# State-space stages: the rows of C loaded broadcast from DRAM, their spread by TensorE dropped, a second work bank

**Profiler page.** One profiled execution on the slowest core, in us unless ns is written; L12 is line 12 of the kernel. 1 busy time (PEld: TensorE's weight loads), 2 busy tenths in 40 slices (PEclk: granted clock), 3 DMA queues, 4 the chain that ended last, 5 costly groups with the idle time before them and its releaser, 6 DMA issues. The chain is left out here.

```text
span 5037.9 us, 65548 instructions
## 1 busy us (share of the span) xinstructions
PE 4151.8 (82%) x20362; PEld 2144.7 (43%) x20424; DVE 3450.4 (68%) x9769; ACT 2032.0 (40%) x4211; POOL 1657.0 (33%) x1582
## 2 busy tenths in 40 slices
PE   7999967699988677877887887874599969998699
PEld 2333322255555235555565565552233323332344
DVE  3545543445533469999999999985598968999311
ACT  1333332233312334444444444442366646664333
POOL 1111100023200014444444444430377747776000
PEclk9999976699955777887787887876799989999799
DMA  1000000000000000000000000000122212221000
GB/s 81 1 1 1 1 1 0 0 2 2 2 1 0 5 0 1 1 1 1 1 1 1 1 1 1 1 1 0 38 68 67 68 39 70 68 66 56 0 6 11
DMA packets 42611, 84.04 MB, mean 17 GB/s; under 512 B 4560, under 2 KB 8656, under 8 KB 42064
## 3 DMA queue, kind: packets, MB, share of 16 engines
q1 hardware_dynamic: 42032, 73.68, 4.7%
q10 hardware_dynamic: 288, 6.73, 0.3%
HBM read 77.77 MB, written 2.62 MB: 16 GB/s over the span
## 5 line engine op out<-in xcount | busy, mean ns | idle before, releaser
L841 PE MATMUL bank<-a2kT,a2qx 128*128 128x32 f32 (+37 forms) x1024 | 509.4, 650 | 292.4 <-ACT a2ex L991 292.4
L968 DVE MATCH_REPLACE8 a2rest<-a2top,a2rest 128x40 f32<-128x40 f32 (+49 forms) x1440 | 600.1, 425 | 0.0
L1112 POOL TENSOR_TENSOR a2ex<-a2ex,a2rest 128x512 f32<-128x512 f32 (+5 forms) x264 | 321.8, 1247 | 798.2 <-ACT a2rest L1002 798.2
L964 DVE MAX8 a2top<-a2rest 128x8 f32<-128x40 f32 (+49 forms) x1440 | 520.1, 425 | 0.0
L865 PE MATMUL bank<-a2v,a2et 128*128 128x129 f32 (+10 forms) x2560 | 416.9, 297 | 25.8 <-ACT a2et L1013 25.6
L610 DVE TENSOR_REDUCE a0nmax<-bank 128x1 f32<-128x256 f32 (+3 forms) x512 | 231.3, 487 | 289.8 <-PE bank L528 289.2
L841 PEld LDWEIGHTS bank<-a2kT,a2qx 128*128 128x128 f32 x1024 | 242.7, 294 | 425.2 <-issue 285.1
L1013 ACT ACTIVATE a2et<-bank 128x512 f32<-128x512 f32 (+2 forms) x344 | 186.3, 566 | 528.2 <-PE bank L858 528.2
L865 PEld LDWEIGHTS bank<-a2v,a2et 128*128 128x128 f32 (+10 forms) x2560 | 336.7, 192 | 102.0 <-ACT a2et L1013 48.2
L680 ACT ACTIVATE a0et<-bank 128x256 f32<-128x256 f32 (+3 forms) x512 | 196.0, 434 | 406.6 <-PE bank L534 406.6
L1800 POOL TENSOR_TENSOR mbbu<-mbdtu,mbbs 128x1024 f32<-128x1024 f32 x128 | 299.5, 2353 | 125.7 <-DVE mbhs L1836 101.8
(11 more groups left out here) (465 smaller groups left out, 8525.8 us busy)
## 6 DMA issues: line engine op xcount, KB each, us to landing
mfbs<-mfb_rows SPq DMA_DIRECT2D x128, 256.0 KB, 3.2
mbbs<-mbb_rows SPq DMA_DIRECT2D x128, 256.0 KB, 3.3
wts<-w_dram ACTq DMA_DIRECT2D x1, 5995.0 KB, 19.7
xT<-xT_dram SPq DMA_DIRECT2D x1, 2048.0 KB, 25.5
out_dram<-t8xn SPq DMA_DIRECT2D x8, 256.0 KB, 2.3
cst<-consts_dram SPq DMA_DIRECT2D x1, 986.0 KB, 19.6
mask<-masks_dram SPq DMA_DIRECT2D x1, 804.0 KB, 21.1
f_wi<-ints_dram ACTq DMA_DIRECT2D x1, 576.0 KB, 4.6
```

Of the source, the lines that this page charges most:

```text
L841: pe.matmul(s_ps[k][:, at:at + w], qx[X % 2][:, n, :, :].rearrange("p h q -> p (h q)"), kT[X // NG % 2][:, 0:w], start=True, stop=False, s ...
L964: dve.max(top[p][:, r, n, :], tile_of(rest[p], k, at, i)).then_inc(found, 1)
L968: dve.match_replace(left, top[p][:, r, n, :], left, TAKEN).then_inc(replaced if r < ROUNDS - 1 else taken, 1)
L1112: pool.tensor_tensor(ex[X % 2][:, at], ex[X % 2][:, at], rest[X % 2][:, at], ALU.subtract).then_inc(kept, 1)
```

**Starting point.**

- median of 3 runs: 5047.94 us (5045.17 to 5053.39)
- profiled execution: 5039.65 us, span 5037.9 us
- busy over the span: PE, DVE, ACT, POOL: 4151.8, 3450.4, 2032.0, 1657.0 us
- 4250 to 4600 us, in the backward stage: PE, DVE, ACT, POOL busy: 326.82, 320.99, 220.36, 262.70 of 350 us
- mfhs, mbhs: scans: 256 each, mean 1206 ns
- mfbs, mbbs: B's loads: 128 each, 256 KB, median 3.2 and 3.3 us from issue to landing
- DMA engines busy, 4250 to 4600 us: 0.22, at 68 GB/s

**Reference program.**

```python
xz = x @ W_in.T
xp, z = jnp.split(xz, 2, axis=-1)                    # 256 channels each
xc = silu(depthwise_causal_conv(xp, W_conv, taps=4) + b_conv)
x_dbl = xc @ W_x.T
dt, Bm, Cm = jnp.split(x_dbl, [DT_RANK, DT_RANK + D_STATE], axis=-1)   # 8, 16, 16
dt = jax.nn.softplus(dt @ W_dt.T + b_dt)
A = -jnp.exp(A_log)

def step(h, inp):
    dt_t, u_t, B_t, C_t = inp
    h = h * jnp.exp(dt_t[:, :, None] * A) + (dt_t * u_t)[:, :, None] * B_t[:, None, :]
    y = jnp.einsum('bdn,bn->bd', h, C_t)
    return (h, y)
...
y = (ys.transpose(1, 0, 2) + xc * Dp) * jax.nn.silu(z)
return y @ W_out.T
```

**Patch.** The rows of C are stored to DRAM with those of B (32 rows instead of 16). For each state SyncE issues a second broadcast load, C's row, into a ring of four tiles, behind a wait for the hc of four states before. The selection matrix, the split on GpSimd, the three matmuls per state and their bank go. VectorE's product hc reads C's row from SBUF. The freed bank becomes a second work bank, so that the halves of the projections use different banks.

```diff
             b_loaded = sems(tag, " ".join(f"b_loaded{i}" for i in range(RING)))
+            c_loaded = sems(tag, " ".join(f"c_loaded{i}" for i in range(RING)))
...
-            b_rows = [nc.dram_tensor(tag + f"b_rows{i}", [NS, T], F32, kind="Internal") for i in range(2)]
+            bc_rows = [nc.dram_tensor(tag + f"bc_rows{i}", [2 * NS, T], F32, kind="Internal") for i in range(2)]
...
-                sel = sb(tag + "sel", [NS, NS, P], BF16, c)
...
-                c_left = sb(tag + "c_left", [NS, T], F32, c)
-                cs = [[sb(tag + f"cs{e}_{i}", [NS, T], BF16, c) for i in range(3)] for e in range(2)]
...
                 bs = [sb(tag + f"bs{i}", [P, T], F32, c) for i in range(RING)]
+                cs = [sb(tag + f"cs{i}", [P, T], F32, c) for i in range(RING)]
...
-                da_ps, c_ps, work, y_ps = bank[0:4], bank[4], bank[5], bank[6:8]
+                da_ps, work, y_ps = bank[0:4], bank[4:6], bank[6:8]
...
-                            sp.dma_start(b_rows[p].ap(), xd[p][NS:2 * NS, :]).then_inc(rows_stored, 16)
+                            sp.dma_start(bc_rows[p].ap(), xd[p][0:2 * NS, :]).then_inc(rows_stored, 16)
...
                             for n in range(NS):
                                 sp.wait_ge(bu_ready, b * NS + n + 1)
-                                sp.dma_start(bs[n % RING][:, :], b_rows[e].ap()[n:n + 1, :].to_broadcast([P, T])).then_inc(b_loaded[n % RING], 16)
+                                sp.dma_start(bs[n % RING][:, :], bc_rows[e].ap()[NS + n:NS + n + 1, :].to_broadcast([P, T])).then_inc(b_loaded[n % RING], 16)
+                                sp.wait_ge(hc_ready, b * NS + n + 1)
+                                sp.dma_start(cs[n % RING][:, :], bc_rows[e].ap()[n:n + 1, :].to_broadcast([P, T])).then_inc(c_loaded[n % RING], 16)
...
                             if i == 0:
                                 if j == 0:
+                                    if not (isinstance(q, int) and q < 2):
+                                        pe.wait_ge(z_taken, 2 * (q - 1))
+                                else:
                                     pe.wait_ge(summed, q)
-                                else:
-                                    pe.wait_ge(p_taken, 2 * q + 1)
-                            mm = pe.matmul(work[:, lo:hi], taps[:, j, k, :], xnT[:, ds(q * T + (lo + s), hi - lo)],
+                            mm = pe.matmul(work[1 - j][:, lo:hi], taps[:, j, k, :], xnT[:, ds(q * T + (lo + s), hi - lo)],
...
                         def project_x(q):
                             pe.wait_ge(xc_ready, q + 1)
                             for j in range(DI):
-                                mm = pe.matmul(work[0:XR, :], W(d + "wx")[:, j * XR:(j + 1) * XR], xc[:, j, :], start=(j == 0), stop=(j == DI - 1))
+                                mm = pe.matmul(work[1][0:XR, :], W(d + "wx")[:, j * XR:(j + 1) * XR], xc[:, j, :], start=(j == 0), stop=(j == DI - 1))
...
                         def widen_dt(q, p, j):
-                            if j == 0:
-                                pe.wait_ge(x_taken, q + 1)
+                            pe.wait_ge(x_taken, q + 1)
+                            at, _, _ = W_AT[d + "wdt"]
+                            pe.matmul(work[j][:, :], wts[2 * NS:XR, at + j * P:at + (j + 1) * P], xd[p][2 * NS:XR, :], start=True, stop=True).then_inc(dt_done, 1)
+
+                        def project_z(b, j, more):
+                            if more:
+                                pe.wait_ge(dt_taken, 2 * b + 3 + j)
+                            elif j == 0:
+                                pe.wait_ge(summed, b + 1)
                             else:
-                                pe.wait_ge(dt_taken, 2 * q + 1)
-                            at, _, _ = W_AT[d + "wdt"]
-                            pe.matmul(work[:, :], wts[2 * NS:XR, at + j * P:at + (j + 1) * P], xd[p][2 * NS:XR, :], start=True, stop=True).then_inc(dt_done, 1)
-
-                        def project_z(b, j, more):
-                            if j == 0:
-                                if more:
-                                    pe.wait_ge(dt_taken, 2 * b + 4)
-                                else:
-                                    pe.wait_ge(summed, b + 1)
-                            else:
-                                pe.wait_ge(z_taken, 2 * b + 1)
-                            pe.matmul(work[:, :], win[:, (DI + j) * P:(DI + j + 1) * P], xnT[:, ds(b * T, T)], start=True, stop=True).then_inc(z_done, 1)
-
-                        def spread_c(G, p, n):
-
-                            pe.wait_ge(hc_ready, G + 1)
-                            for i in range(3):
-                                mm = pe.matmul(c_ps[:, :], sel[:, n, :], cs[p][i][:, :], start=(i == 0), stop=(i == 2))
-                            mm.then_inc(c_done, 1)
+                                pe.wait_ge(z_taken, 2 * b)
+                            pe.matmul(work[j][:, :], win[:, (DI + j) * P:(DI + j + 1) * P], xnT[:, ds(b * T, T)], start=True, stop=True).then_inc(z_done, 1)
 
                         def collect(G, n):
+                            pe.wait_ge(hc_ready, G + RING + 1)
                             for j in range(DI):
                                 mm = pe.matmul(y_ps[j][:, :], ident, hc[n % 2][:, j, :], start=False, stop=(n == NS - 1), skip_group_check=True)
                             mm.then_inc(y_done, 1)
 
                         def project_out(b):
                             pe.wait_ge(ys_ready, b + 1)
-                            pe.wait_ge(z_taken, 2 * b + 2)
                             for j in range(DI):
-                                mm = pe.matmul(work[:, :], wout[:, j * P:(j + 1) * P], ys[:, j, :], start=(j == 0), stop=(j == DI - 1))
+                                mm = pe.matmul(work[0][:, :], wout[:, j * P:(j + 1) * P], ys[:, j, :], start=(j == 0), stop=(j == DI - 1))
...
-                                G = b * NS + n
-                                if n < NS - 1:
-                                    spread_c(G + 1, e, n + 1)
-                                elif more:
-                                    pe.wait_ge(split_ready, b + 2)
-                                    spread_c(G + 1, 1 - e, 0)
-                                else:
-                                    pe.wait_ge(hc_ready, G + 2)
                                 extras(b, e, n, more, first)
-                                collect(G, n)
-
-                        pe.wait_ge(setup, 1 + DI)
+                                collect(b * NS + n, n)
...
-                        spread_c(0, 0, 0)
...
-                        def split_c(q, p):
-
-                            pool.wait_ge(x_taken, q + 1)
-                            pool.tensor_tensor(cs[p][0][:, :], xd[p][0:NS, :], C("ones")[0:NS, 0:1].to_broadcast([NS, T]), ALU.mult).then_inc(splits, 1)
-                            pool.wait_ge(splits, 3 * q + 1)
-                            pool.tensor_tensor(c_left[:, :], xd[p][0:NS, :], cs[p][0][:, :], ALU.subtract).then_inc(splits, 1)
-                            pool.wait_ge(splits, 3 * q + 2)
-                            pool.tensor_tensor(cs[p][1][:, :], c_left[:, :], C("ones")[0:NS, 0:1].to_broadcast([NS, T]), ALU.mult).then_inc(splits, 1)
-                            pool.wait_ge(splits, 3 * q + 3)
-                            pool.tensor_tensor(cs[p][2][:, :], c_left[:, :], cs[p][1][:, :], ALU.subtract).then_inc(split_ready, 1)
...
-                                if n == 13 and more:
-                                    split_c(b + 1, 1 - e)
                             if more:
                                 step_sizes(b + 1, 1 - e)
 
                         pool.sem_inc(bu_ready, RING)
-                        split_c(0, 0)
...
-                                dve.wait_ge(c_done, G + 1)
+                                dve.wait_ge(c_loaded[n % RING], 16 * (b * (NS // RING) + n // RING) + 16)
                                 dve.wait_ge(y_done, G + 1)
-                                dve.tensor_tensor(hc[p][:, :, :], hs[p][:, :, :], c_ps[:, :].unsqueeze(1).to_broadcast([P, DI, T]),
+                                dve.tensor_tensor(hc[p][:, :, :], hs[p][:, :, :], cs[n % RING][:, :].unsqueeze(1).to_broadcast([P, DI, T]),
                                                   ALU.mult).then_inc(hc_ready, 1)
...
-                        dve.tensor_copy(sel[:, :, :], ident[0:NS, 0:NS].unsqueeze(2).to_broadcast([NS, NS, P])).then_inc(setup, 1)
...
-                        dve.sem_inc(hc_ready, 1)
+                        dve.sem_inc(hc_ready, RING)
...
-                            act.activation(xp[:, j, :], work[:, :], ACT.Identity, bias=W(d + "bconv")[:, j:j + 1]).then_inc(p_taken, 1)
+                            act.activation(xp[:, j, :], work[1 - j][:, :], ACT.Identity, bias=W(d + "bconv")[:, j:j + 1]).then_inc(p_taken, 1)
...
```

(38 more changed lines are left out.)

**Forecast.** VectorE and TensorE shared the limit; afterwards mutually exclusive GpSimd and VectorE products would set it: 61.8 us plus 4 a sequence, 65.8 against 63.64, over 16 sequences +35 us, about 5083 us, within 4975 to 5165.

**Outcome.** Change in run time: +0.43%.

The changed kernel takes 5068.21 us in the median of five runs (5064.34 to 5080.51), against 5047.94 us before: a ratio of 1.0043, with an interval of 1.0029 to 1.0058. It is slower, by 15 to 29 us. The profiled execution has a span of 5070.8 us, against 5037.9.

What follows compares the result with a forecast made beforehand.

Steps and rivals of the forecast that it cites:

- the loads, or the lateness of B's: Follow-ups' rival: the second 256 KB load per state, and B's load waiting behind it, cost the time; no chance given.
- VectorE's waits for TensorE's spread of C, 66.5 us, go: Just ahead of hc in both stages: waits of 40.4 and 26.1 us vanish with TensorE's three matmuls per state.
- the case that nothing collides: Rival: hc and GpSimd's products overlap as now and the 66.5 us of waits simply go: 4981 us, one chance in five.
- The product keeps its length of 1.22 us: VectorE's hc per state: with hs and C both in SBUF its length should stay near 1.22 us.
- The two exclude each other: Per sequence: 18 GpSimd products, 42.3 us, and 16 hc, 19.5 us, run one after the other: 61.8 us.
- the estimate of 4 us: Per sequence: handovers, and bu starting late when B lands behind C, add 4 us, 0.25 us a state.
- Where hc's growth lies: Per state: handovers and late bu, which makes hc wait for its end, were put at 0.25 us each.
- Against 63.64 us a sequence before, +35 us in all: Between the gates of two sequences: 65.8 us instead of 63.64, over 16 sequences +35 us.
- The order of turns: Worse case after the scans: GpSimd starts first, costing hc up to 2.35 us; a fifth of 256 states adds 120 us.
- Late loads of B counted as a cost: On SyncE's queue: B lands behind C, bu starts late and hc waits; counted with handovers in 4 us a sequence.

**Why the prediction was right.**

The main cause of the 20 us is that VectorE's product with C (hc), once both its operands lie in SBUF, and GpSimd's products of two SBUF operands can't run at the same time. With the operand put back into PSUM, and all the new loads kept, the kernel took 4968.0 us, and the product, mean 1647 and 1626 ns in the changed kernel, was back at 1220 in every instance. That the loads, or the lateness of B's, were the cost is ruled out by the same run, in which GpSimd still waited 109.8 us for B in the backward stage. The reverse holds too: the kernel before with nothing but this operand moved to SBUF took 5211.8 us.

Step by step:

- *VectorE's waits for TensorE's spread of C, 66.5 us, go.* They did: 1.8 us are left. With the operand in PSUM, where this gain stands alone, the kernel took 4968 us, against the 4981 forecast for the case that nothing collides. In the profile its two stages are 74.4 us shorter than before: 60.6 of the 66.5 us went, and 10.1 of the 12.2 us for which VectorE had waited ahead of the addition to y_sum.
- *The product keeps its length of 1.22 us.* Undisturbed it does (90 of 256 instances under 1.25 us). Its growth to 1.64 us in the mean is waiting: 3.32 us where a GpSimd product of 2.34 us had started 0.11 us earlier, 1.22 us where the product itself came first. All 166 longer ones end 1.08 or 1.09 us after a GpSimd product.
- *The two exclude each other, so 18 GpSimd products and 16 of VectorE's take 61.8 us for each sequence of 512 tokens, and handovers and late loads of B add 4 us.* The sum of 65.8 us came out: between the starts of two sequences the mean is 65.3 us in the forward and 66.5 us in the backward stage. For 59.9 and 60.2 us of these one of the two kinds of product was running, a little under 61.8, as the recorded lengths overlap a little at each turn: an hc that waited ends 1.08 us after GpSimd's product, and not 1.22. For 5.4 and 6.3 us neither was. That the estimate of 4 us came so near was luck: with only the order of C's and B's loads changed these idle stretches were 11.4 and 14.0 us, and a sequence took 70.8 and 73.8 us. So the products one after the other give a floor, of some 60 us, and what comes on top depends on who waits for whom.
- *Where hc's growth lies.* The extra was spread evenly in the forecast, 0.25 us for each of the 16 states. Of hc's 106.6 us of growth, 51.8 us lie in the last and the first state of each sequence, when GpSimd runs dtu and several bu back to back; the other 14 states have 0.245 us each. The likeness of the two figures is chance, as one is time beyond the products and the other is waiting that runs beside them.
- *Against 63.64 us a sequence before, +35 us in all.* This term was mis-sized on two sides. One distance, between VectorE's multiplications by silu(z) in two sequences that follow each other, was read for the whole; over the first states of all eight sequences the mean distance is 63.0 us, so that the stages grew by more, 44.2 us between first and last hc. And nothing was taken off for the shorter way into the stages, about 10 us for both. The two offset each other, which is luck too: the profiled span grew by 32.9 us, close to the 35 forecast. The medians are 20.3 us apart: the profiled execution of before lay 8.3 us under its median and that of the changed kernel 4.4 us over.
- *The order of turns.* That each collision costs hc at most one GpSimd product, 2.35 us, was wrong: in the kernel before with this operand in SBUF 14 of VectorE's products took 6.7 us, each behind the rest of one GpSimd product and two whole ones. The changed kernel escapes this, its longest hc being 3.38 us.
- *Late loads of B counted as a cost.* They were late: GpSimd waited 134.9 and 147.9 us for them in the two stages, against 19.0 and 22.1 before. But with C's loads moved back so that B's came early, the kernel took 5156.3 us. Of the 88 us more, 39 are new waits for C's rows, most of them behind the store of the next sequence's rows in the same queue, and 49 are further growth of hc, 69 of them now over 2.6 us instead of 32. So no run shows the lateness of B as a cost of its own, and where it was taken away, more collisions were long.

The Trainium skill, page "SBUF — State Buffer", section "Who interferes with whom", says that a VectorE instruction with two SBUF inputs contends with a GpSimd instruction that reads SBUF, and that issue order decides which one blocks. The changed kernel's trace agrees with both: 3.24 us for GpSimd's product when VectorE's was first, 3.32 us for VectorE's when GpSimd's was first, and in all 217 pairs that overlap by more than 0.2 us the one recorded first also ended first; before, with VectorE's second operand in PSUM, 1.22 and 2.36 us stood side by side. The kernel before with this operand in SBUF differs on the order: there 14 of VectorE's products were recorded 1.00 to 1.02 us ahead of a GpSimd product that ended before them. The measurement decides: the recorded start doesn't always tell who goes first.

**What to carry to other kernels.**

Before an operand of a VectorE instruction is moved from PSUM to SBUF, look at what GpSimd does at that time: the copy through PSUM that looks like a waste may be what lets the two run at once. Here hc grew by 106.6 us without it, more than the 66.5 us of waits that it had cost VectorE. And when waits vanish from the table, compare the mean length of the instructions behind them, as a blocked instruction counts as busy.

**What the runs showed of the hardware.**

A VectorE product that asks for SBUF while GpSimd has products ready doesn't always get the next turn. In the kernel before with hc's operand in SBUF it waited 14 times for the rest of one bu, another bu and dt, 5.6 us in all, before its own 1.08 us, each time at the same state. In the changed kernel the turns alternated (bu 3.24, 2.34, 3.33 us, with hc 3.32 us between). What decides this wasn't settled.

The doubled DMA traffic, 0.40 instead of 0.22 of the DMA engines' time from 4250 to 4600 us, hardly lengthened a load: in the changed kernel B's rows landed 3.4 us after issue and C's 3.2, against 3.2 and 3.3 for B's before.
